# A token-mixer stack: the third key's product added by an accumulating DMA that GpSimd issues

## The diff under test

GpSimd no longer adds with an instruction of its own. It issues a DMA from `PV[:, i, 2, :]` to `PV[:, i, 1, :]` (128 rows of 512 float32, 256 KB) that adds to what lies at the destination. The completion of a DMA counts 16 on a semaphore, and there is now one semaphore for each half and query; TensorE waits for that of the query which it transposes next, also at the two places (queries 1 and 3 of half 0) that a later count covered before.

```diff
-        pv_added = [sem(f"pv_added{h}") for h in range(2)]
+        pv_added = [[sem(f"pv_added{h}_{i}") for i in range(4)] for h in range(2)]
...
                 wait, ends = waiter(pe, t)
+
+                def wait_added(h, i, at):
+                    if t + at > 0:
+                        pe.wait_ge(pv_added[h][i], 16 * min(t + at, NB))
+
...
-                    wait(pv_added[1], 0, 3)
+                    wait_added(1, 3, 0)
...
-                    wait(pv_added[0], 1, 0)
+                    wait_added(0, 0, 1)
...
+                    wait_added(0, 1, 1)
                     o_transposes(0, 1)
...
-                    wait(pv_added[0], 1, 2)
+                    wait_added(0, 2, 1)
...
+                    wait_added(0, 3, 1)
                     o_transposes(0, 3)
-                    wait(pv_added[1], 1, 0)
+                    wait_added(1, 0, 1)
                     wait(hgT_kept[1], 0)
                     ends(tp0_users, 7)
+                    wait_added(1, 0, 1)
                     o_transposes(1, 0)
...
-                    wait(pv_added[1], 1, 1)
+                    wait_added(1, 1, 1)
                     wait(rest_kept[0], 3)
                     ends(tp1_users, 9)
+                    wait_added(1, 1, 1)
                     o_transposes(1, 1)
...
-                    wait(pv_added[1], 1, 2)
+                    wait_added(1, 2, 1)
                     ends(tp0_users, 9)
+                    wait_added(1, 2, 1)
                     o_transposes(1, 2)
...
             def add_last_key(h, i):
 
-                pool.tensor_tensor(PV[:, i, 1, :], PV[:, i, 1, :], PV[:, i, 2, :], ALU.add
-                                   ).then_inc(pv_added[h], 1)
+                pool.dma_start(PV[:, i, 1, :], PV[:, i, 2, :], accum_op=ALU.add
+                               ).then_inc(pv_added[h][i], 16)
```

## The computation

```python
x_in = _layer_norm(x, ln_w, ln_b)
qkv = (x_in @ w_qkv.T).reshape(slen, bsz, NUM_HEAD, 3 * HEAD_DIM)
q, k, v = jnp.split(qkv, 3, axis=-1)
scores = jnp.einsum('ibnd,jbnd->ijbn', q, k) * scale
attn = jax.nn.softmax(scores, axis=1)
attn_out = jnp.einsum('ijbn,jbnd->ibnd', attn, v)   # sum over the keys j
return x + attn_out.reshape(slen, bsz, -1) @ w_out.T
```

## Where the time went without the edit

| | before |
|---|---|
| median of 3 runs | 1098.67 us (1098.41 to 1099.48) |
| the profiled execution: its own time, its span | 1098.26 us, 1096.3 us |
| TensorE (PE) busy | 1001.8 us, 91% |
| VectorE (DVE) busy | 874.9 us, 80% |
| GpSimd (POOL) busy | 866.2 us, 79% |
| ScalarE (ACT) busy | 580.5 us, 53% |
| mean granted TensorE clock | 0.965 |
| share of the chain that ended last | PE 87%, DVE 5%, ACT 4%, POOL 3% |

### Profiler output for the unedited kernel

One profiled execution on the slowest core, in us unless ns is written; L12 is line 12 of the kernel. 1 busy time (PEld: TensorE's weight loads), 2 busy tenths in 40 slices (PEclk: granted clock), 3 DMA queues, 4 the chain that ended last, 5 costly groups with the idle time before them and its releaser, 6 DMA issues.

```text
span 1096.3 us, 19535 instructions
## 1 busy us (share of the span) xinstructions
PE 1001.8 (91%) x7274; PEld 725.2 (66%) x7274; DVE 874.9 (80%) x1650; ACT 580.5 (53%) x1417; POOL 866.2 (79%) x970
## 2 busy tenths in 40 slices
PE   2358799999999999999999999999999999989873
PEld 2344567676777767676777777676867677656662
DVE  3356989898979888898989798888989897977711
ACT  1345456557464746555574647565564746462412
POOL 1224889889898989899898989898998989787752
PEclk9769899999999999999999999999999999999986
DMA  7000000000000000001000000000010000000000
GB/s 262 1 0 20 20 1 16 25 1 21 21 20 21 21 20 21 20 4 37 1 21 20 20 21 20 21 21 20 2 40 1 21 20 1 21 1 20 1 20 19
DMA packets 20071, 24.14 MB, mean 22 GB/s; under 512 B 1693, under 2 KB 18698, under 8 KB 19850
## 3 DMA queue, kind: packets, MB, share of 16 engines
q1 hardware_dynamic: 19978, 22.91, 6.4%
HBM read 14.52 MB, written 8.39 MB: 21 GB/s over the span
## 4 chain that ended last, share of the span: by engine, by line
PE 87%; DVE 5%; ACT 4%; POOL 3%; issue 1%; DMA 0%; SPq 0%; POOLq 0%; DVEq 0%; ACTq 0%
PE qkv_ps L377 36%; PE acc L453 15%; PE tp L445 10%; PE acc L429 7%; PE tp L386 5%; PE acc L401 5%; PE tp L411 3%; PE acc L437 1%; PE acc L460 1%; PE tp L393 1%; PE tp L364 1%; ACT junk_rows L660 1%; PE tp L418 1%; DVE QK L1302 1%; ACT FFN L667 1%
## 5 line engine op out<-in xcount | busy, mean ns | idle before, releaser
L945 POOL TENSOR_TENSOR PV<-V,PR 128x1536 f32<-128x1536 f32 x128 | 352.8, 2762 | 24.2 <-DVE PR L1326 24.2
L1302 DVE TENSOR_TENSOR QK<-K,qkv_ps 128x1536 f32<-128x1536 f32 x128 | 219.5, 1744 | 35.4 <-PE qkv_ps L377 30.9
L1309 DVE TENSOR_REDUCE SC<-QK 128x24 f32<-128x1536 f32 x128 | 221.0, 1739 | 0.0
L953 POOL TENSOR_TENSOR PV<-PV 128x512 f32<-128x512 f32 x128 | 162.3, 1273 | 4.7
L377 PE MATMUL qkv_ps<-W_HI,DHI 128*128 128x512 f16 x384 | 146.8, 382 | 2.4 <-DVE QK L1302 1.2
L377 PE MATMUL qkv_ps<-W_HI,DLO 128*128 128x512 f16 x384 | 146.8, 382 | 0.0
L377 PE MATMUL qkv_ps<-W_LO,DHI 128*128 128x512 f16 x384 | 146.6, 382 | 0.0
L453 PE MATMUL acc<-W_OUT_HI,OT_HI 128*128 128x256 f16 x512 | 139.7, 273 | 0.1
L453 PE MATMUL acc<-W_OUT_HI,OT_LO 128*128 128x256 f16 x512 | 139.6, 273 | 0.0
L453 PE MATMUL acc<-W_OUT_LO,OT_HI 128*128 128x256 f16 x512 | 139.6, 273 | 0.0
L445 PE MATMUL tp<-identity,PV 128*128 128x128 f32 x1024 | 133.8, 277 | 3.9 <-POOL PV L953 3.9
(11 more groups left out here) (150 smaller groups left out, 2293.7 us busy)
## 6 DMA issues: line engine op xcount, KB each, us to landing
X<-in_x SPq DMA_DIRECT2D x16, 512.0 KB, 3.8
out_x<-X SPq DMA_DIRECT2D x16, 512.0 KB, 2.9
PV<-in_w_qkvT SPq DMA_DIRECT2D x3, 1024.0 KB, 11.8
FFN<-in_w_v SPq DMA_DIRECT2D x1, 1024.0 KB, 5.1
V<-in_w_outT SPq DMA_DIRECT2D x1, 768.0 KB, 6.9
W_FFN<-in_w_ffnT SPq DMA_DIRECT2D x1, 335.0 KB, 3.5
WO_A<-in_o_wT SPq DMA_DIRECT2D x1, 256.0 KB, 2.8
V<-in_w_outT SPq DMA_DIRECT2D x1, 256.0 KB, 7.8
```

The source lines that it names most:

```text
L945: pool.tensor_tensor(PV[:, i, :, :].rearrange("p j (g d) -> p j g d", g=HH), V[h][:, :, :].rearrange("p j (g d) -> p j g d", g=HH), PR[h][ ...
L953: pool.tensor_tensor(PV[:, i, 1, :], PV[:, i, 1, :], PV[:, i, 2, :], ALU.add).then_inc(pv_added[h], 1)
L1302: dve.tensor_tensor(QK[i % 2][:, :, :], K[h][:, :, :], qkv_ps[QKV_BANK[g]][:, None, :].broadcast_to([P, NKEY, FH]), ALU.mult).then_inc(qkv ...
L1309: summed[i % 2] = mark(dve.tensor_reduce(SC[h][:, i, 1:4, :], QK[i % 2][:, :, :].rearrange("p j (g d) -> p j g d", g=HH), AX.X, ALU.add))
```

## A guess before measuring

TensorE was taken to bound the kernel where the change acts. 1098.7 us plus 16 waits of 1.2 us (19 us) plus about 2 us in the last slot gave 1120 us, 8 times in 10 between 1101 and 1160.

## Timing with the edit

The edit cost 2.9% of the run time.

| | before | after |
|---|---|---|
| median of 3 runs | 1098.67 us (1098.41 to 1099.48) | 1130.39 us (1129.05 to 1131.51) |
| ratio, 95% interval | | 1.0286 (1.0263 to 1.0310) |
| span of the profiled execution | 1096.3 us | 1128.3 us |
| GpSimd busy | 866.2 us | 828.0 us |

The kernel is 31.7 us slower, although GpSimd does 38 us less. First the page of the kernel after. The rows of part 1 give the busy time, those of part 5 busy time and mean ns, then the idle time in front and what ended it; those of part 3 give packets, MB and the share of 16 DMA engines; the last line is a DMA issue with its time to landing.

The account below looks back on a forecast made before the run.

Parts of the forecast that it names:

- TensorE bounds the kernel, so time taken off GpSimd is worth nothing: From 160 to 480 us TensorE is busy for all 320 us, GpSimd for 283.53; GpSimd time saved gains nothing by itself.
- The tightest addition decides, and GpSimd can hardly start it sooner: Query 0 of half 1 has 2.3 us from start to its transposes; only about 0.3 us can be won.
- A landing after 3 to 5 us: The adding DMA that GpSimd issues lands after 3 to 5 us, against 1.28 us for the addition.
- A wait of 1.2 us in each slot: TensorE waits 0.4 to 2.4 us in each of 16 slots, taken as 1.2 us: 19 us in all.
- The additions behind it are covered by that wait: The pairs behind query 0 of half 1 add no wait beyond the 1.2 us in a slot.
- About 2 us in the last slot, beyond its share of the waits: In the last slot nothing fills the wait, which adds about 2 us.
- An issue dearer than the addition: An issue of, say, 2.5 us adds 10 us to GpSimd's 53 of 60 in a slot, pushing time past 1150 us.

## Review

### Why the prediction was right, and where its terms were off

The main cause of the 31.7 us is one of the eight additions of a slot, that of query 0 in the second half of the heads (half 1). As a DMA its sum reaches TensorE 3.5 us after the issue, instead of 1.28 us after the start of the addition, and TensorE, which is busy all the time there and takes its list in order, stands still for about 1.5 us in nearly every slot. A slot went from 60.51 to 62.13 us, and 16 x 1.62 = 25.9 us of the 31.7 come from that one place. With a DMA at this place alone the kernel took 1122.20 us, 23.0 above the kernel before on the same chip; with the three tightest additions of a slot back on GpSimd and the other five as DMAs 1103.58 us, as with no DMA and the new waits alone (1103.39). With this one addition alone back on GpSimd it took 1114.79 us: that gives back 15.6 us and not 25.9, since smaller waits at the next addition appear and the start-up of that kernel was longer.

- *TensorE bounds the kernel, so time taken off GpSimd is worth nothing.* Right. GpSimd's busy time fell by 38 us and the time rose by 31.7. The kernel with the five DMAs of a slot that have room enough was no faster either (1103.58 us against 1099.18).
- *The tightest addition decides, and GpSimd can hardly start it sooner.* Right for the place, and right with GpSimd's list in its order. The work even began later against TensorE's list: measured from the start of the eight transposes of query 3 of half 0, which TensorE does right before the eight of this query, the addition started 1.37 us ahead (507.90 to 509.27), the issue 0.93 us (518.86 to 519.79). The room from issue to use was about 1.9 us where 2.3 had been counted. But the reason given, that the weights come only 0.3 us before the product, holds for the product alone: it is done at 515.43, 3.4 us before the issue, and GpSimd works on the gate in between. No run moved the issue ahead of that work.
- *A landing after 3 to 5 us.* Right where it counts: 3.3 to 3.4 us for the tightest addition in all 16 slots. Elsewhere it was often more: 46 of the 128 DMAs took over 4 us, the longest 6.4, and query 2 of half 0, which is issued together with the 512 KB load of the next input, took 5.5 to 5.9 us in 12 slots without being waited for. That the tightest one has no such neighbour was not foreseen. The range was taken from far rows, a 512 KB store (2.9 us) and one of the two 256 KB loads on the page of the kernel before (2.8 us; the other took 7.8), so that it held here is partly luck.
- *A wait of 1.2 us in each slot.* This is the term that was too small: 1.62 us a slot, 25.9 us instead of 19. The 1.62 are the wait of 1.51 and about 0.11 us, which the additional wait instruction cost between two transposes even when it was met.
- *The additions behind it are covered by that wait.* Right in the usual slot. It failed in one, where the DMA of query 1 took 5.74 us to land and TensorE waited 1.00 us for it too, and in the last, where it waited 3.69 us for query 1, about as long as before the change (3.88). With the tightest addition back on GpSimd, a smaller wait appeared at query 1 (0.24 us in a slot).
- *About 2 us in the last slot, beyond its share of the waits.* It was less there, about 1.1 us; with 0.7 in the start-up and 0.5 in the slot before the last, start-up and end brought about 2.2. Two things were missing in the sum, together 3.6 us: that late landing, and one wait of 2.24 us, after which the granted clock fell to the lower level, so that matmuls took 0.63 us instead of 0.38 for about 3 us.
- *An issue dearer than the addition* was the far side of the range. It didn't happen: 0.96 us against 1.27, or 1.13 against 1.30 with the idle time in front.

The forecast of 1120 us fell 10 us short of 1130.39: 6.7 us by the size of the wait, 3.6 by the two things that were missing. The direction, the place and the mechanism were those of the prediction.

What the 3.5 us are made of was taken for granted, and the runs tell a part of it. With a DMA that copies in the same place, and so leaves one key out of the sum, the landing took 2.4 us and the kernel 1108.13 us. So the adding brings 1.1 us of landing and about 22 us of kernel time. The wait in a slot fell from 1.51 to 0.20 us, by more than the 1.1 us, as the issue of the copy also stood 0.3 us earlier against TensorE's list (1.23 us ahead of the eight transposes in front of its own, instead of 0.93). The adding issue is 0.35 us longer, and its packets hold the DMA engines 0.8 us longer. The Trainium skill ("DMA: Bandwidth & Descriptors", section "Anatomy of one DMA — SWDGE (gpsimd) path") gives a fit of 2.0 us and a microsecond for each 436 KB; for 256 KB that is an estimate of 2.6 us. The copy comes near it (2.4 us); the accumulating transfer does not (3.5 us).

### What to carry to other kernels

Before work is moved from an engine to a DMA, look for the one consumer with the least room between the start of the work and its use, in the engine that takes its list in order: if the landing is longer than that room, the difference is paid in every slot, however idle the engine becomes that was relieved. Move only the pieces that have the room: here five of eight could go without a price that can be measured, but also without a gain. And a DMA that adds is not priced by a DMA that copies: here 3.5 us against 2.4. Nor does one landing stand for all: beside a 512 KB load the same transfer took 5.5 to 5.9 us.

### What was not expected of the hardware

- Adding in place of copying made the landing of a 256 KB DMA from SBUF to SBUF 1.1 us longer: 144 packets and 1.53 us of the 16 DMA engines against 80 packets and 0.73 us for the copy.
- An accumulating DMA of 256 KB that GpSimd issued within 0.2 us of a 512 KB load from SyncE landed after 5.5 to 5.9 us, and at the same place without the load after 3.4.
- Waits of about 1.5 us left TensorE's granted clock at its full level in slot after slot (1.00 on average from 160 to 480 us), while it fell to the lower level after the one of 2.24 us.
- One more semaphore wait, already met, cost TensorE 0.11 us between two groups of transposes (2.11 us against 2.00 for sixteen).
